# Six attention layers written out instead of looped, and the output projection done once for two blocks of queries

**Profile.** How to read it: one execution, slowest core, us unless ns; L and a number is a source line. 1 busy time by engine, 2 the same in 40 slices (tenths; PEclk the granted TensorE clock), 3 DMA queues, 4 the chain that set the end, 5 groups by cost and what they waited for, 6 DMA issues and landing times. The chain is left out here.

```text
span 4225.6 us, 70085 instructions
## 1 busy us (share of the span) xinstructions
PE 3476.3 (82%) x23384; PEld 2210.3 (52%) x23434; DVE 2756.0 (65%) x8696; ACT 2172.0 (51%) x5082; POOL 1391.5 (33%) x1081
## 2 busy tenths in 40 slices
PE   4824872486999899989989998999899958966888
PEld 3702331133676477657756774677477623433455
DVE  4665658565886688578848884887588645555433
ACT  1022321244887588568847884887488622322321
POOL 0201000002664466356616662665366310000000
PEclk6756986688999999999999999999999978986899
DMA  0004300321000000000000001000100014103100
GB/s 22 1 6 78 36 7 0 61 34 32 4 5 23 9 5 5 23 9 4 4 28 5 5 5 29 4 5 4 28 5 4 4 39 44 17 17 74 28 12 10
DMA packets 132936, 77.77 MB, mean 18 GB/s; under 512 B 56010, under 2 KB 124632, under 8 KB 132572
## 3 DMA queue, kind: packets, MB, share of 16 engines
q1 hardware_dynamic: 132572, 73.21, 8.8%
HBM read 52.35 MB, written 13.64 MB: 16 GB/s over the span
## 5 line engine op out<-in xcount | busy, mean ns | idle before, releaser
L1795 PE MATMUL psum<-Wqkv,xs 128*128 128x512 f32 x1152 | 619.7, 625 | 69.6 <-issue 22.3
L2006 POOL TENSOR_TENSOR t<-qk,TB 128x512 f32<-128x512 f32 x384 | 574.2, 1516 | 142.8 <-ACT sqk L2032 142.8
L1959 DVE CUSTOM_DVE_ANT_0 sml<-psum,win,nrq 128x160 f32<-128x160 f32 (+1 forms) x1536 | 471.5, 363 | 171.8 <-PE psum L1819 169.2
L2084 ACT ACTIVATE el<-sml,nml 128x160 f32<-128x160 f32 (+1 forms) x1536 | 510.0, 408 | 53.6 <-DVE nml L1959 51.9
L2011 POOL TENSOR_TENSOR t<-t,t 128x1024 f32<-128x1024 f32 x192 | 458.2, 2386 | 15.1
L1195 ACT ACTIVATE PT<-psum 128x1024 f32<-128x1024 f32 (+1 forms) x256 | 245.6, 969 | 397.7 <-PE psum L1038 221.1
L2014 POOL TENSOR_TENSOR t<-t,rt 128x512 f32<-128x512 f32 x192 | 201.4, 1049 | 647.7 <-DVE rt L1924 647.3
L1841 PEld LDWEIGHTS psum<-VV,pO 128*128 128x128 f32 x3072 | 379.2, 192 | 62.3 <-issue 37.3
L1841 PE MATMUL psum<-VV,pO 128*128 128x65 f32 x3072 | 389.0, 270 | 11.4 <-ACT pO L2099 6.1
L1001 PE MATMUL psum<-KS,QS 48*128 48x256 bf16 (+2 forms) x1024 | 195.6, 306 | 185.4 <-DMA KS<-qk_parts 90.7
L1819 PE MATMUL psum<-kTl,qTl 64*128 64x160 f32 (+1 forms) x3072 | 293.7, 310 | 0.0
(11 more groups left out here) (511 smaller groups left out, 6590.6 us busy)
## 6 DMA issues: line engine op xcount, KB each, us to landing
qk_parts<-parts SPq DMA_DIRECT2D x24, 512.0 KB, 2.6
QS<-qk_parts SPq DMA_DIRECT2D x384, 32.0 KB
KS<-qk_parts SPq DMA_DIRECT2D x384, 32.0 KB
Wqkv<-in_L_ffn_Wqkv_dram SPq DMA_DIRECT2D x18, 512.0 KB, 4.7
VP<-VV SPq DMA_DIRECT2D x192, 32.5 KB, 1.9
Wo<-in_L_ffn_Wo_dram SPq DMA_DIRECT2D x6, 512.0 KB, 6.3
mi<-in_mask_Bx1xSxS_ik_dram SPq DMA_DIRECT2D x1, 2048.0 KB, 8.5
WV<-in_L_ffn_expert_wv_dram SPq DMA_DIRECT2D x4, 512.0 KB, 5.8
```

The costliest lines, as they stand in the source:

```text
L1795: nc.tensor.matmul(F[:, :], xs[:, u // 2 % 2, u % 2 * P:(u % 2 + 1) * P], Wqkv[:, w:w + CH], start=True, stop=True).then_inc(p_full, 1)
L1959: last = nc.vector.tensor_tensor_reduce(sm[:, c % 2, k, 0:W], SC[c % 2][:, hh, x * W:(x + 1) * W], win[:, u % 2, 0, KW - W:KW], nrq8[:, u ...
L2006: nc.gpsimd.tensor_tensor(t2[:, :, H, d * H2:(d + 1) * H2], qk[:, :, H, (1 - d) * H2:(2 - d) * H2], TB[:, u % 2, :, d * H2:(d + 1) * H2].u ...
L2084: last = nc.scalar.activation(e[:, c % 2, k, KW - W:KW], sm[:, c % 2, k, 0:W], ACT.Exp, scale=-1.0, bias=nm[:, c % 2, k:k + 1])
```

**Old kernel.**

| | before |
|---|---|
| median time (lowest to highest of 3) | 4229.09 us (4228.21 to 4239.44) |
| profiled execution: its time, its span | 4227.34 us, 4225.6 us |
| instructions | 70085 |
| TensorE matmul busy, share of the span | 3476.3 us, 82% |
| VectorE, ScalarE, GpSimd busy | 2756.0, 2172.0, 1391.5 us |
| instruction queues | 3.15 MB and 1.41 MB |
| projection matmuls (L1861) recorded | 1536, of 128 columns |
| first matmul of layers 1, 2, 5, 6 starts at | 1020.68, 1418.85, 2617.41, 3013.76 us |
| transposes of L1853 waiting for the residual of L1977 | 22.5 us in 36 waits |

**Computes.**

```python
def attn_layer(x, Wqkv, qs, ksc, Wo):
    q, k, v = jnp.split(x @ Wqkv, 3, -1)          # to 16 heads of 64
    q = l2norm(q) * qs
    k = l2norm(k) * ksc
    ...                                           # rotary embedding
    out = local_attention(q, k, v)                # window of 32
    out = out.transpose(0, 2, 1, 3).reshape(b, n, INNER)   # INNER = 1024
    return out @ Wo                               # Wo: 1024 x 128
for i in range(DEPTH):                            # DEPTH = 6
    x = attn_layer(shift_tokens(x), Wqkv[i], q_scale[i], k_scale[i], Wo[i]) + x
    x = ffn_layer(shift_tokens(x), ln_g[i], ln_b[i], W1[i], b1[i], W2[i], b2[i]) + x
```

**Modification.** The loop over the layers is now a Python loop, so that all six layers are written out in the program and the layer's number is a constant. `oT` holds two units. The projection and the residual run after odd units only, on 256 columns (both units of a pair) instead of 128; the transposes and copies stay per unit and half, and the counts of `w_full` and `w_free` are five per pair instead of six. `Wo`, the number of transposes and the order of the slots stay.

```diff
--- before.py
+++ after.py
@@ -1719,12 +1719,14 @@
             pO, pP = sb("pO", [P, 2, 4, P]), sb("pP", [P, 2, WIN])
             rec = sb("recl", [P, 4])
             ob = sb("ob", [P, LH, LD])
-            oT = sb("oTl", [P, 8, P])
+            oT = sb("oTl", [P, 2, 8, P])
             block = s.enter_context(nc.Block())
             SC = (C.psum[:, 2:4, :], C.psum[:, 4:6, :])
             bankO, bankW = C.ps[6], C.ps[7]
             Wqkv, Wo, scl, scw, base, win = L.Wqkv, L.Wo, L.scl, L.scw, L.base, L.win
             SLOTS = range(-5, NU + 2)
+            turned_at = lambda u, half: 5 * (u // 2) + 2 * (u % 2) + half
+            projected_at = lambda pair: 5 * pair + 4
             known = lambda u: 0 <= u < NU
             width = lambda u: (P, KW)[u % 2]
             first_key = lambda u: (WIN, 0)[u % 2]
@@ -1847,18 +1849,18 @@
                     if not known(u):
                         return
                     pe.wait_ge(o_kept, 4 * u + 2 * half + 2)
-                    if 3 * u + half > 0:
-                        pe.wait_ge(w_free, 3 * u + half)
+                    if turned_at(u, half) > 0:
+                        pe.wait_ge(w_free, turned_at(u, half))
                     for g in range(4):
                         mm = nc.tensor.transpose(bankW[:, g * P:(g + 1) * P], ob[:, 8 * half + 2 * g:8 * half + 2 * g + 2, :].rearrange("p h d -> p (h d)"), C.ident[:, :])
                     mm.then_inc(w_full, 1)
 
                 def project(u):
-                    if not known(u):
-                        return
-                    pe.wait_ge(w_free, 3 * u + 2)
+                    if not known(u) or u % 2 == 0:
+                        return
+                    pe.wait_ge(w_free, projected_at(u // 2))
                     for g in range(8):
-                        mm = nc.tensor.matmul(bankW[:, 0:P], Wo[:, g, :], oT[:, g, :], start=(g == 0), stop=(g == 7))
+                        mm = nc.tensor.matmul(bankW[:, 0:2 * P], Wo[:, g, :], oT[:, :, g, :], start=(g == 0), stop=(g == 7))
                     mm.then_inc(w_full, 1)
 
                 for u in SLOTS:
@@ -1964,17 +1966,17 @@
                         return
                     dve.wait_ge(o_ready, 4 * u + c + 1)
                     if u >= 1 and c % 2 == 0:
-                        dve.wait_ge(w_full, 3 * (u - 1) + c // 2 + 1)
+                        dve.wait_ge(w_full, turned_at(u - 1, c // 2) + 1)
                     v = bankO[:, 0:4 * (LD + 1)].rearrange("p (k d) -> p k d", k=4)
                     st.then(nc.vector.reciprocal(rec[:, :], v[:, :, LD]))
                     nc.vector.tensor_tensor(ob[:, 4 * c:4 * c + 4, :], v[:, :, 0:LD], rec[:, :].unsqueeze(2).to_broadcast([P, 4, LD]), ALU.mult).then_inc(o_kept, 1)
 
                 def residual(u):
-                    if not known(u):
-                        return
-                    dve.wait_ge(w_full, 3 * u + 3)
-                    x = C.XT[:, u * P:(u + 1) * P]
-                    nc.vector.tensor_tensor(x, x, bankW[:, 0:P], ALU.add).then_inc(w_free, 1)
+                    if not known(u) or u % 2 == 0:
+                        return
+                    dve.wait_ge(w_full, projected_at(u // 2) + 1)
+                    x = C.XT[:, (u - 1) * P:(u + 1) * P]
+                    nc.vector.tensor_tensor(x, x, bankW[:, 0:2 * P], ALU.add).then_inc(w_free, 1)
 
                 for u in SLOTS:
                     front_scale(u + 1, 1)
@@ -2101,8 +2103,8 @@
                 def keep_o(u, half):
                     if not known(u):
                         return
-                    act.wait_ge(w_full, 3 * u + half + 1)
-                    nc.scalar.activation(oT[:, 4 * half:4 * half + 4, :].rearrange("p g q -> p (g q)"), bankW, ACT.Copy).then_inc(w_free, 1)
+                    act.wait_ge(w_full, turned_at(u, half) + 1)
+                    nc.scalar.activation(oT[:, u % 2, 4 * half:4 * half + 4, :].rearrange("p g q -> p (g q)"), bankW, ACT.Copy).then_inc(w_free, 1)
 
                 for u in SLOTS:
                     weights(u, 1)
@@ -2400,9 +2402,8 @@
             local_attention(nc, C, L, layer)
             feed_forward(nc, C, L, layer_after)
 
-        with nc.Fori(0, LDEPTH - 1) as layer:
-            one_layer(layer, layer + 1)
-        one_layer(LDEPTH - 1, None)
+        for layer in range(LDEPTH):
+            one_layer(layer, layer + 1 if layer + 1 < LDEPTH else None)
         add_input(nc, C, L.X0)
```

**After the run.** The kernel now needs 0.73% less time.

The changed kernel takes 4195.19 us (median of 7 runs, 4179.14 to 4213.23) against 4228.21 us before (7 runs, 4221.89 to 4239.44): 33 us less, a ratio of 0.9927 with a 95% interval of 0.9909 to 0.9946. The profiled execution took 4189.63 us, its span is 4187.5 us.

A forecast was written before the change was run, and what follows sets the result against it. The prediction took TensorE as the limit inside the local attention. Its terms, 16 + 3 + 15 + 4 = 38 us off 4229 us, were shaded slightly to 4192 us, range 4177 to 4208.

The forecast's parts named there:

- wider matmuls: Attention's projection: 16 matmuls of 256 columns per two units take 3.44 us instead of 3.78, saving 16 us over all layers.
- fewer waits for the PSUM bank: Transposes after the projection: the residual releases the bank half as often, saving 3 us of 22.5 us waited.
- the loop's idle time: Between layers: TensorE's 5.60 us gap becomes 1.90 us, saving 3.7 us at each of four back edges, 15 us.
- matmuls at half pace behind the loop's edge: First matmuls after each long loop gap: some 1 us more per edge should come back, 4 us.
- The strongest way to the other side: Layers' longer code misses fetches; 3.44 us projection stalls softmax 1.5 us in 48 pairs, 72 us, about 4263 us; slower 0.02.

**Why the prediction was right in its time and wrong in several of its terms.**

The prediction gave 4192 us with a range of 4177 to 4208; 4195.19 us were measured, 33 us under before where 36 had been forecast. It had added up 16 us for wider matmuls, 3 us for fewer waits for the PSUM bank, 15 us for the loop's idle time and 4 us for matmuls at half pace behind the loop's edge. Only the 15 us came as priced. That the sum held is luck: too much was put down for the width, too little for the waits, and nothing for the end of a layer.

- The main cause. The gain comes in two parts, and each was measured alone: with only the six layers written out the kernel took 4218.0 us, with only the projection per pair 4214.5 us, against 4230.4 us for the kernel before in the same job, 12 and 16 us. Both together gave 33 us. The first part is TensorE's idle time at the loop's edges, 15.0 us less. The second is mainly a wait of TensorE, 0.63 us per pair of units, for a small addition on VectorE that gives the PSUM bank back, 22.5 us in all, which went; a part of it is lost again at the end of each layer.

- The loop's gaps were forecast right. The reasoning was that TensorE's idle time of 5.2 to 5.9 us at the loop's end would become the 1.9 us seen where the fifth pass left the loop, 3.7 us at each of four places, 15 us. In the trace the idle time before the five later layers fell from 24.2 to 9.2 us, 15.0 us. The Trainium skill's page "Runtime: NRT & Kernel Launch", section "Instruction fetch mechanics", says that a taken branch whose target is not among the instructions already fetched forces a fetch before execution goes on. The trace agrees in the place: the long gaps of 5.2 to 5.9 us stand at the loop's four taken branches, and without them none of the five later layers starts behind a gap of more than 2.3 us; no run here separated the fetch from the loop's other costs.

- A further 4 us were forecast from the matmuls that ran at half pace after each long gap. In the changed kernel this gain came and was larger: the first 14 matmuls of layers 2 to 5 took 30.6 us in sum instead of 36.8 us. But it did not always last. With the layers alone written out the same matmuls took 4.8 us less, while the low clock turned up in the first matmuls of three feed-forwards instead, 5.8 us in sum, and later in the attentions, which all six together took 2077.7 us against 2076.6 us before; so this part measured 12 us alone where 19 had been put down.

- The step that failed first: the term for the wider matmuls, 16 us. The prediction took 1.89 us for each of a pair's projections and ascribed 0.34 us a pair to 128 columns costing more than their share. The second projection of a pair held TensorE only 1.79 us, and 32 matmuls of 128 columns in one piece held it 3.57 us, 16 of 256 columns 3.45 us. With the projection per pair but narrow matmuls the whole kernel took 4196.0 us. So the width is worth 0.12 us a pair, at most 6 us.

- The second: the term for the PSUM bank, which the projections and the transposes share. The prediction took 3 us from the 22.5 us that the transposes waited for the residual, the addition that gives the bank back, because it would come half as often. This was the main source of the projection's gain. Once per pair the transposes of the next outputs stood 0.63 us, waiting for a residual that began 2.7 us after the projection's last matmul had ended, because VectorE had 3.65 us of other work in front of it in its fixed order. The pair's time fell by 0.79 us, and the wait, 22.5 us in 36 places, went altogether. It went because TensorE asks for the bank later, and not because VectorE gives it back sooner: the residual begins 4.61 us after the projection's start before and after, but the transposes come 5.99 us after it instead of 4.40 us, as the pair's projection holds TensorE longer. That the wait is a cost of its own was shown without touching the projection: with the layers written out, making the residual before that work took 22.2 us of waits away, a pair from 40.69 to 40.18 us, and the kernel from 0.9970 to 0.9935 of the time before, 15 us. The same move also shortened one of VectorE's operations there from over 1 us to 0.16 us in most of its executions, so it does not say how much of the delay was the order alone.

- What was missing in the sum: the end of a layer. Up to the projection behind the fourteenth of a layer's sixteen units the six attentions became 44.4 us shorter in sum, behind it 27.6 us longer, which leaves 16.8 us. The last projection has nothing beside it and is now twice as large, and it runs after TensorE had gaps of 0.7 us between short pieces, when the granted clock falls from 1.00 to 0.50: 6.20 us on average against 3.12 us before, 18.5 of the 27.6 us. At a granted clock of 1.00 throughout it would have been 3.72 us against 2.05 us, 10 us for six layers; that is an estimate from single rows of the two kinds. With the last pair projected unit by unit again the kernel took 4183.1 us, 47 us under before instead of 33. The Trainium skill's page "TensorE: Matmul & The Clock Gate", Part 1 on the clock gate, says that TensorE's clock is halved when it has been idle. The trace agrees on the halving: the same 16 matmuls took 6.61 us there at a granted clock of 0.56, and 3.72 us at 1.00 at the same place in the kernel that has the projection per pair and keeps the loop. It does not show long idle time as its condition, since ahead of the fall TensorE was never idle for more than 0.8 us at a time.

- The strongest way to the other side was that the 3.44 us piece would stall the softmax, and the longer code the instruction fetch. In the steady part TensorE was busy 163.67 of 164 us with the long piece in it, and the written-out attentions took as long as the looped ones to 1.1 us in 2077. Neither happened.

Open is why the low clock appears at the end of some layers and not of others; it differed between layers of one execution that did the same work ahead of it, and no run here controlled it.

**What to carry to other kernels.**

When an operation is made rarer, look at what waits for its consumer and in which place of its engine's order that consumer stands: here a small addition queued behind 3.65 us of VectorE work cost TensorE 0.63 us a pair of units, the matmul's shape 0.12 us, and moving one line recovers 0.51 us of it. A larger batch costs where the pipeline runs empty, since the last piece is exposed in full and may run at the lower clock; with the last one small again this kernel took some 14 us less. Price loop edges by a place in the trace where the same boundary has no branch, as the last pass has.

**What the runs showed of the hardware.**

- The same 16 matmuls of 256 columns (eight f32 ones) lasted 3.62 us in the steady part and 3.72 us at the end of a layer, both at a granted clock of 1.00, and up to 6.61 us at the end of other layers, at 0.56. In the kernel before and in the changed one TensorE was never idle for more than 0.8 us at a time in the 25 us ahead of a layer's last projection.
- In a long string, a recorded matmul of 128 columns costs 3.57 / 32 = 0.112 us and one of 256 columns 3.45 / 16 = 0.216 us; a string of 16 of 128 columns on its own held TensorE 1.79 to 1.89 us, 0.112 to 0.118 us each.
- A VectorE operation on 128 x 16 elements took 1.23 us in one place and 0.17 us in another of the kernel before:

```profile
1205.68 0.17 DVE L1913 TENSOR_SCALAR n<-n 128x16 f32<-128x16 f32 x1
...
1220.28 1.23 DVE L1913 TENSOR_SCALAR n<-n 128x16 f32<-128x16 f32 x1
1221.43 0.28 DVE L1977 TENSOR_TENSOR XT<-XT,psum 128x128 f32<-128x128 f32 x1
```

GpSimd's work at that moment, in the same trace:

```profile
1218.01 3.48 POOL L2006 TENSOR_TENSOR t<-qk,TB 128x512 f32<-128x512 f32 x2
1221.56 2.36 POOL L2011 TENSOR_TENSOR t<-t,t 128x1024 f32<-128x1024 f32 x1
```

The long one ends at 1221.51, as GpSimd's two operations end at 1221.49, and the late residual stands right behind it. It is so in all 192 executions of this operation in the kernel before: in 102 of them it took 1.01 to 2.33 us, a GpSimd operation was running when it began, and it ended within 0.04 us of the end of one; in the other 90 it took 0.16 to 0.17 us, and no GpSimd operation was running. That VectorE was held by GpSimd is a reading of these rows; no run changed GpSimd's work alone. By an estimate from these rows, had the long one taken 0.17 us the residual would have been done by 1220.65, ahead of 1221.22, where TensorE began to wait.
